# Cross-attention and feed-forward on one core: which engine empties which PSUM tile, and when P.V and the x tiles run

## Chip, core and metric

One core of a Trainium2 chip runs the whole kernel. The metric is the device time of one execution in microseconds (us), the median of several runs. PE is TensorE, DVE is VectorE, ACT is ScalarE, POOL is GpSimd and SP is SyncE.

## The reference

```python
# x (2, 2048, 512), ctx (2, 128, 512), mask (2, 1, 2048, 128), 16 heads of 32
q, k, v = layernorm(x) @ Wq.T + bq, ctx @ Wk.T + bk, ctx @ Wv.T + bv     # by heads
scores  = where(mask == 0, -1e9, q @ k.T / sqrt(32))
x = x + (softmax(scores) @ v) @ Wo.T + bo
x = x + relu(layernorm(x) @ W1 + b1) @ W2 + b2                           # W1 (512, 2048)
```

## The kernel before

The 4096 rows of x are cut into 8 blocks of 512 (two batches, four pairs), each of four tiles of 128 rows. An attention stage runs over the blocks, then a feed-forward stage over the same blocks. The first and last pair of blocks are written out, the pairs between are a loop of two blocks a turn, and x2 goes to DRAM between the stages. Large products are made of three fp32r matmuls a step: every operand is split into a high part and a low part (`three`), and a product takes four such steps.

A block of attention is 16 slots (`UNITS`), one per unit: four heads are a group (16 slots are four groups of four), and a unit is one head of a group for all 512 rows. At a group's first slot PE makes `scores` for the four units into four PSUM banks. DVE adds the mask and takes the maximum (`read_scores`, two units in a group's first slot, then one, then one). ACT takes exponentials and row sums (`exps`), DVE inverts the sum (`invert`), POOL scales (`scale`), and PE transposes the unit three slots late (`turn`, `LAG`). ACT copies the transposed tile to SBUF (`pT_out`), and PE multiplies a group's four with v (`p_v`), in the slots of `PV_SLOTS`; the result oT is split in a high part (`oT_out`, ACT) and a low part (`oT_low`, DVE).

Two PSUM banks form a ring (`RING`) that transposes of P, P.V and the transposed x tiles (`x_turn`) use in turn, in program order: `ring` makes each wait until the item two before it has left its bank. Two other banks (`JOB_BANK`) take the jobs in turn: "q" products of this block for the next groups, "q0" for the next block, and "o", the output projection of the block before. `STEPS` says which steps of which job stand in which slot. DVE empties q jobs (`q_out`) and adds o jobs to the residual (`x2_sum`); one semaphore, `job_out`, counts both.

The x of the next blocks is handled beside this: `STATS_SLOTS` (bn_stats, bn_aggr on DVE), `RSTD_SLOT` (POOL), `APPLY_SLOTS` (normalise, DVE), then `X_SLOTS` (transposes on PE, split on DVE by `x_both`), after which SP reloads the tile. Every engine runs its own list in order; DVE does the emptying of slot u - 1 (`late`) at the start of its slot u, ahead of reading scores.

Of the kernel before, what the change touches and what calls it, by code (L numbers as in the profile page):

```python
# [69 lines left out]
}  # L70
X_SLOTS = {6: 0, 8: 1, 9: 2, 10: 3}
# [27 lines left out]

class Block:  # L100
# [50 lines left out]
    def q_ready(self, c):  # L151

        if c:
            return self.job("q", c) + 1
        return N_PRO if self.first else self.prev().job("q0") + 1
# [22 lines left out]
def build(nc, x, ctxT, mask, wqT, bq, wkT, bk, wvT, bv, woT, bo, w1, b1, w2, b2, x2_dram, out):  # L178
    ctx = ExitStack()
    with ctx:  # L180
# [170 lines left out]
        def _(sp):  # L351
# [106 lines left out]
        def _(pe):  # L458
# [107 lines left out]
            job_steps(0, JOB_BANK[0], "q0", 0, 0, KC)  # L566
            pe.wait_ge(k_ready, 2)

            def attention(blk):
                for u in range(UNITS):  # L570
# [5 lines left out]
                    for kind, which, k0, k1 in STEPS[u]:  # L576
# [498 lines left out]
```

## Time and profile before

| | us |
|---|---|
| median of 3 runs | 1121.26 (1117.56 to 1121.72) |
| the profiled execution | 1115.18 |
| its span, first to last instruction | 1113.4 |
| attention stretch of it, first scores to first feed-forward product | 362.9 |

The profiled execution is shorter than the median run by 6.1 us. The span can be cut at the instants at which PE starts a group's scores; the stretches between are what the views below compare. A busy PE is not PE at its peak, since ends of matmuls are modelled; start times show the waits better.

### The profile page before, as it was taken

To read this page: it belongs to the slowest core of one execution; us is meant where nothing else is said; L and a number is where in the kernel's file an instruction comes from. 1 tells how busy PE (TensorE), PEld (TensorE's weight loads), DVE (VectorE), ACT (ScalarE), POOL (GpSimd) and SP (SyncE) were. 2 spreads that over 40 slices of the span, in tenths; PEclk is the share of its full clock that TensorE was granted. 3 is DMA by queue.
4 is the path that set the end of the run, shared out by engine and by line. 5 is a ranking of instruction groups with operands and counts; after the bars stand their busy time and mean duration, and the time that the engine had idled before them with its cause. 6 is when DMAs were issued, how large, how long until landed. Compare 5 with 4: busy or idle time off the path is not lost.

```text
span 1113.4 us, 18059 instructions
## 1 busy us (share of the span) xinstructions
PE 1070.2 (96%) x5988; PEld 850.5 (76%) x5988; DVE 520.6 (47%) x1833; ACT 392.1 (35%) x1348; POOL 332.8 (30%) x314
## 2 busy tenths in 40 slices
PE   8789999999999799999999999999999999999998
PEld 7456676666666578888888888888888888888887
DVE  6768778678787534342243233224224224323222
ACT  3678787788778611111111111111111111111110
POOL 2466556565586869510002002002002002000100
PEclk9999999999999999999999999999999999999999
DMA  9102132121422263030030012003003003002001
GB/s 331 29 21 86 58 106 67 59 95 58 143 95 87 76 189 114 1 114 1 1 102 12 0 38 75 0 3 110 0 0 113 0 0 113 0 0 75 1 1 38
DMA packets 46191, 67.09 MB, mean 60 GB/s; under 512 B 4272, under 2 KB 17072, under 8 KB 46128
## 3 DMA queue, kind: packets, MB, share of 16 engines
q1 hardware_dynamic: 45696, 66.34, 18.1%
q8 instruction: 27, 0.44, 0.2%
q14 instruction: 36, 0.29, 0.1%
q10 hardware_dynamic: 432, 0.01, 0.0%
HBM read 49.56 MB, written 16.78 MB: 60 GB/s over the span
## 4 chain that ended last, share of the span: by engine, by line
PE 72%; issue 9%; POOL 8%; DVE 6%; ACT 4%; DMA 1%; SPq 0%; POOLq 0%; DVEq 0%
PE bank L461 22%; PE bank L463 22%; PE bank L462 22%; POOL sc L961 5%; ACT sc L696 3%; DVE sc L862 2%; POOL res L948 1%; PE bank L510 1%; PE bank L489 1%; PE bank L531 1%; PE bank L521 1%; DMA wq_raw<-in_wqT 1%; ACT pT L689 1%; DVE xT_hi L768 1%; PE bank L539 1%
## 5 line engine op out<-in xcount | busy, mean ns | idle before, releaser
L737 ACT ACTIVATE h_raw<-bank,b_col 128x512 f32<-128x512 f32 x128 | 88.2, 690 | 592.7 <-PE bank L463 592.7
L892 DVE CAST h_hi<-h_raw 128x512 fp32r<-128x512 f32 x128 | 64.9, 507 | 457.0 <-ACT h_raw L737 457.0
L696 ACT ACTIVATE sc<-sc,neg_max 128x128 f32<-128x128 f32 x512 | 198.7, 391 | 78.0 <-DVE neg_max L862 76.2
L461 PE MATMUL bank<-w_chunk,h_lo 128*128 128x512 f32 x512 | 200.4, 391 | 0.0
L461 PE MATMUL bank<-xT_hi,w_chunk 128*128 128x512 f32 x512 | 199.4, 389 | 0.0
L463 PE MATMUL bank<-w_chunk,h_hi 128*128 128x512 f32 x512 | 199.3, 389 | 0.0
L463 PE MATMUL bank<-xT_hi,w_chunk 128*128 128x512 f32 x512 | 199.3, 389 | 0.0
L462 PE MATMUL bank<-w_chunk,h_hi 128*128 128x512 f32 x512 | 199.3, 389 | 0.0
L462 PE MATMUL bank<-xT_lo,w_chunk 128*128 128x512 f32 x512 | 199.2, 389 | 0.0
L961 POOL TENSOR_TENSOR sc<-sc,row_inv 128x512 f32<-128x512 f32 x128 | 137.8, 1079 | 148.9 <-DVE row_inv L851 148.9
L948 POOL TENSOR_TENSOR res<-res,b_row 128x512 f32<-128x512 f32 x32 | 45.3, 1448 | 411.1 <-DMA res<-x_between 411.1
L862 DVE CUSTOM_DVE_ANT_0 sc<-bank,mask_bias 128x128 f32<-128x128 f32 x512 | 115.2, 285 | 14.6 <-PE bank L510 13.5
L463 PEld LDWEIGHTS bank<-xT_hi,w_chunk 128*128 128x128 f32 x512 | 96.1, 188 | 20.0
L461 PEld LDWEIGHTS bank<-xT_hi,w_chunk 128*128 128x128 f32 x512 | 96.1, 188 | 19.9
L463 PEld LDWEIGHTS bank<-w_chunk,h_hi 128*128 128x128 f32 x512 | 96.1, 188 | 19.9
L462 PEld LDWEIGHTS bank<-xT_lo,w_chunk 128*128 128x128 f32 x512 | 96.1, 188 | 19.9
L462 PEld LDWEIGHTS bank<-w_chunk,h_hi 128*128 128x128 f32 x512 | 96.2, 188 | 19.5
L461 PEld LDWEIGHTS bank<-w_chunk,h_lo 128*128 128x128 f32 x512 | 96.1, 188 | 19.5
L896 DVE TENSOR_TENSOR h_lo<-h_raw,h_hi 128x512 fp32r<-128x512 f32 x128 | 100.3, 784 | 3.4
L521 PEld LDWEIGHTS bank<-ident,sc 128*128 128x128 f32 x512 | 60.8, 142 | 52.1 <-issue 13.1
L696 ACT ACTIVATION_READ_ACCUMULATOR sc<-sc,neg_max 128x1 f32 x512 | 97.0, 190 | 0.0
L521 PE MATMUL bank<-ident,sc 128*128 128x128 f32 x512 | 80.1, 280 | 8.6 <-ACT pT L689 6.4
(61 smaller groups left out, 1258.0 us busy)
## 6 DMA issues: line engine op xcount, KB each, us to landing
xn<-in_x SPq DMA_DIRECT2D x32, 256.0 KB, 2.7
res<-in_x SPq DMA_DIRECT2D x32, 256.0 KB, 2.7
x_between<-res SPq DMA_DIRECT2D x32, 256.0 KB, 2.1
w_stage<-in_w SPq DMA_DIRECT2D x32, 256.0 KB, 3.3
xn<-x_between SPq DMA_DIRECT2D x32, 256.0 KB, 2.6
res<-x_between SPq DMA_DIRECT2D x32, 256.0 KB, 3.4
out<-res SPq DMA_DIRECT2D x32, 256.0 KB, 2.2
mask_sb<-in_mask SPq DMA_DIRECT2D x8, 256.0 KB, 3.2
```

Of the source, the lines that this page charges most:

```text
L461: pe.matmul(out_ap, a_lo, b_hi, start=start, stop=False)
L462: pe.matmul(out_ap, a_hi, b_lo, start=False, stop=False)
L463: return pe.matmul(out_ap, a_hi, b_hi, start=False, stop=stop)
L489: last = pe.transpose(dst[:, w], xn[:, t, w], ident[:, :])
L521: last = pe.transpose(dst[:, t * P:(t + 1) * P], sc[:, u % DEPTH, t, :], ident[:, :])
L696: last = act.activation(sc[:, n, t, :], sc[:, n, t, :], ACT.Exp, bias=neg_max[:, n, t:t + 1], scale=-1.0, accum_out=row_sum[:, n, t:t + 1])
L737: act.activation(h_raw[:, m % 2, :], UP_BANK[m % 2][:, :], ACT.Relu, bias=b1_col[:, m:m + 1]).then_inc(relued, 1)
L862: last = dve.tensor_tensor_reduce(sc[:, u % DEPTH, t, :], S_BANK[j][:, t * KEYS:(t + 1) * KEYS], mask_bias[:, blk.b, t, :], -1.0, 3.4e38, ...
L892: dve.tensor_copy(h_hi[:, m % 2, :], h_raw[:, m % 2, :]).then_inc(hi_done, 1)
L896: dve.tensor_tensor(h_lo[:, m % 2, :], h_raw[:, m % 2, :], h_hi[:, m % 2, :].bitcast(F32), ALU.subtract).then_inc(h_ready, 1)
L948: pool.tensor_tensor(res[:, t, :], res[:, t, :], row[:], ALU.add).then_inc(biased, 1)
L961: pool.tensor_tensor(sc[:, n], sc[:, n], row_inv[:, n, :].unsqueeze(2).to_broadcast([P, 4, KEYS]), ALU.mult).then_inc(scaled, 1)
```

## The change

Four things. P.V moves from ahead of its slot's transposes to behind them (and behind an x tile), so directly ahead of the next group's scores; the ring order follows. Both halves of oT are made by DVE (`oT_both`), and q is copied out of PSUM by ACT with its bias (`q_copy`), between a slot's exponentials and its pT copy; `job_out` becomes `q_out` and `o_out`. The statistics of x are taken right after the reload, so one block ahead, and the x slots, normalisation and steps are dealt out anew. SP reloads two tiles before the first store.

```diff
-    0: [("q", 1, 0, 1)], 1: [("q", 1, 1, 4)], 2: [("q", 2, 0, 3)], 3: [("q", 2, 3, 4)],
-    4: [("o", 0, 0, 1)], 5: [("o", 0, 1, 4)], 6: [("q", 3, 0, 2)], 7: [("q", 3, 2, 3)],
-    8: [("q", 3, 3, 4)], 9: [("o", 1, 0, 2)], 10: [("o", 1, 2, 4)], 11: [("o", 2, 0, 2)],
-    12: [("o", 2, 2, 4)], 13: [("q0", 0, 0, 3)], 14: [("q0", 0, 3, 4), ("o", 3, 0, 2)], 15: [("o", 3, 2, 4)],
+    0: [("q", 1, 0, 1)], 1: [("q", 1, 1, 4)], 2: [("q", 2, 0, 2)], 3: [("q", 2, 2, 4)],
+    4: [("o", 0, 0, 1)], 5: [("o", 0, 1, 4)], 6: [("q", 3, 0, 3)], 7: [("q", 3, 3, 4)],
+    8: [("o", 1, 0, 1)], 9: [("o", 1, 1, 3)], 10: [("o", 1, 3, 4), ("o", 2, 0, 1)], 11: [("o", 2, 1, 3)],
+    12: [("o", 2, 3, 4)], 13: [("q0", 0, 0, 3)], 14: [("q0", 0, 3, 4), ("o", 3, 0, 2)], 15: [("o", 3, 2, 4)],
-X_SLOTS = {6: 0, 8: 1, 9: 2, 10: 3}
+X_SLOTS = {2: 0, 5: 1, 9: 2, 10: 3}
 PV_SLOTS = {3: 3, 7: 0, 11: 1, 15: 2}
-STATS_SLOTS = {0: 0, 1: 1, 2: 2, 3: 3}
-RSTD_SLOT = 4
-APPLY_SLOTS = {5: 0, 7: 1, 8: 2, 9: 3}
-BIAS_SLOTS = {2: 0, 5: 1, 8: 2, 11: 3}
+STATS_SLOTS = {5: 0, 9: 1, 13: 2, 14: 3}
+RSTD_SLOT = 15
+APPLY_SLOTS = {1: 0, 3: 1, 6: 2, 7: 3}
+BIAS_SLOTS = {1: 0, 5: 1, 9: 2, 12: 3}
...
-    if slot in PV_SLOTS:
-        RING.append(("pv", PV_SLOTS[slot] - (GROUPS if PV_SLOTS[slot] == GROUPS - 1 else 0)))
     RING.append(("turn", slot - LAG))
     if slot in X_SLOTS:
         RING.append(("x", X_SLOTS[slot]))
+    if slot in PV_SLOTS:
+        RING.append(("pv", PV_SLOTS[slot] - (GROUPS if PV_SLOTS[slot] == GROUPS - 1 else 0)))
...
+                reload(0)
+                reload(1)
                 if not blk.first:
+                    store(0)
                     residual(0)
+                reload(2)
+                reload(3)
...
-                    if blk.first and u == LAG:
-                        pe.wait_ge(v_ready, B)
-                    if blk.pv(u):
-                        p_v(blk, PV_SLOTS[u], late_by=int(PV_SLOTS[u] == GROUPS - 1))
                     if not (blk.first and u < LAG):
                         turn(blk, u)
                     if u in X_SLOTS:
                         t = X_SLOTS[u]
+                        if blk.first and u == min(X_SLOTS):
+                            pe.wait_ge(v_ready, B)
                         x_turn(ring(blk, "x", t), t, blk.x_no(t) + 1)
+                    if blk.pv(u):
+                        late_by = int(PV_SLOTS[u] == GROUPS - 1)
+                        p_v(blk, PV_SLOTS[u], ring(blk, "pv", PV_SLOTS[u] - late_by * GROUPS), late_by)
...
-                act.activation(oT_hi[:, of.batch, c, :], pv_bank(slot)[:, :], ACT.Copy).then_inc(oT_hi_done, 1)
+            def q_copy(job, src, c, units):
+
+                act.wait_ge(job_done, job + 1)
+                wait(act, scored, units)
+                act.activation(qT[:, c % 2, :], src[:, :], ACT.Identity, bias=bq_col[:, c:c + 1]).then_inc(q_out, 1)
...
                     exps(blk, u)
-                    if blk.pv(u):
-                        oT_out(blk, u)
+                    for kind, which, job, n in blk.jobs(u):
+                        if kind == "q":
+                            q_copy(job, JOB_BANK[n], which, blk.at(UNITS, TILES * (which - 1)))
+                        elif kind == "q0":
+                            q_copy(job, JOB_BANK[n], 0, blk.at(UNITS, TILES * (GROUPS - 1)))
                     if not (blk.first and u < LAG):
                         pT_out(blk, u)
...
+            def oT_both(blk, slot):
                 of, c = blk.pv(slot)
                 src = RING_BANK[RING.index(("pv", c - (GROUPS if c == GROUPS - 1 else 0))) % 2]
+                dve.wait_ge(pv_done, of.at(GROUPS, c + 1))
+                dve.tensor_copy(oT_hi[:, of.batch, c, :], src[:, :]).then_inc(oT_hi_done, 1)
                 dve.wait_ge(oT_hi_done, of.at(GROUPS, c + 1))
                 dve.tensor_tensor(oT_lo[:, of.batch, c, :], src[:, :],
                                   oT_hi[:, of.batch, c, :].bitcast(F32), ALU.subtract).then_inc(oT_ready, 1)
...
-            q_out(0, JOB_BANK[0], 0, 0)
+            for t in range(TILES):
+                count(t, 32)
+                mean(TILES + t, t)
```

Three places in the order of the instructions. Lines of the changed kernel are its own: L535 there is L521 of before (transposes of P), L503 is L489 (x), L544 is L531 (P.V), L524 is L510 (scores), L477 to L479 are L461 to L463, L712 is L689 (pT), L719 is L696 (exponentials), L808 and L810 make oT.

PE, first block of the loop, from slot 2's transposes (before) and from behind slot 2's x tile (after) to the scores of group B. Before:

```order
L521 MATMUL bank<-ident,sc 128x128 x4
L461 MATMUL bank<-xT_hi_65,wq_lo 128x512
L462 MATMUL bank<-xT_lo_66,wq_hi 128x512
L463 MATMUL bank<-xT_hi_65,wq_hi 128x512
L531 MATMUL bank<-pT,v_sb 32x512 x4
L519 REGISTER_ALU
L521 MATMUL bank<-ident,sc 128x128 x4
L175 REGISTER_ALU
L506 REGISTER_ALU
L510 MATMUL bank<-kT,qT 128x128 x16
```

After:

```order
L477 MATMUL bank<-xT_hi_65,wq_lo 128x512
L478 MATMUL bank<-xT_lo_66,wq_hi 128x512
L479 MATMUL bank<-xT_hi_65,wq_hi 128x512
L477 MATMUL bank<-xT_hi_65,wq_lo 128x512
L478 MATMUL bank<-xT_lo_66,wq_hi 128x512
L479 MATMUL bank<-xT_hi_65,wq_hi 128x512
L533 REGISTER_ALU
L535 MATMUL bank<-ident,sc 128x128 x4
L544 MATMUL bank<-pT,v_sb 32x512 x4
L186 REGISTER_ALU
L520 REGISTER_ALU
L524 MATMUL bank<-kT,qT 128x128 x16
```

P.V stood between the matmuls and the transposes of slot 3 and now stands between these and the scores; slot 3 has two steps where it had one.

ACT, the same block, slots 1 to 3: sc is a unit's exponentials. Before:

```order
L696 ACTIVATE sc,row_sum<-sc,neg_max 128x128 x4
L683 REGISTER_ALU
L689 ACTIVATE pT<-bank 128x512
L694 REGISTER_ALU
L696 ACTIVATE sc,row_sum<-sc,neg_max 128x128 x4
L689 ACTIVATE pT<-bank 128x512
L694 REGISTER_ALU
L696 ACTIVATE sc,row_sum<-sc,neg_max 128x128 x4
L706 REGISTER_ALU
L710 ACTIVATE oT_hi<-bank 128x512
L175 REGISTER_ALU
L689 ACTIVATE pT<-bank 128x512
```

After:

```order
L719 ACTIVATE sc,row_sum<-sc,neg_max 128x128 x4
L725 ISA
L727 ACTIVATE qT<-bank,bq_col 128x512
L706 REGISTER_ALU
L712 ACTIVATE pT<-bank 128x512
L717 REGISTER_ALU
L719 ACTIVATE sc,row_sum<-sc,neg_max 128x128 x4
L712 ACTIVATE pT<-bank 128x512
L717 REGISTER_ALU
L719 ACTIVATE sc,row_sum<-sc,neg_max 128x128 x4
L725 REGISTER_ALU
L727 ACTIVATE qT<-bank,bq_col 128x512
```

The oT_hi copy of slot 3 is gone; a qT copy stands in slot 1 and another in slot 3, each ahead of the pT copy of its slot.

DVE, the start of the same block, up to the first read of scores (sc with neg_max). Before:

```order
L792 TENSOR_TENSOR oT_lo<-bank,oT_hi 128x512
L784 ISA
L785 REGISTER_ALU
L786 TENSOR_TENSOR res<-bank,res 128x512
L856 ISA
L175 REGISTER_ALU
L859 ISA
L862 ISA sc,neg_max<-bank,mask_bias 128x128
```

After:

```order
L808 CAST oT_hi<-bank 128x512
L810 TENSOR_TENSOR oT_lo<-bank,oT_hi 128x512
L800 ISA
L801 REGISTER_ALU
L802 TENSOR_TENSOR res<-bank,res 128x512
L872 ISA
L186 REGISTER_ALU
L875 ISA
L878 ISA sc,neg_max<-bank,mask_bias 128x128
```

The cast to oT_hi is added ahead of oT_lo; the residual sum and the reads of scores follow as before.

## Rows read from the trace of the kernel before

**Rows 1.** The page: busy us, share of the span, instructions.

```profile
PE 1070.2 (96%) x5988; PEld 850.5 (76%) x5988; DVE 520.6 (47%) x1833; ACT 392.1 (35%) x1348; POOL 332.8 (30%) x314
```

**Rows 2.** Busy time by stretch: its bounds, its us, each engine busy.

```profile
21.49:70.35 48.86, 38.45 (x292) 25.31 (x292) 32.42 (x172) 32.63 (x143) 25.35 (x26) 0.97 0.23 71
...
203.56:250.09 46.53, 41.85 (x337) 30.32 (x336) 34.43 (x176) 35.66 (x149) 25.36 (x23) 1.00 0.23 74
...
sum 268.35, PE 250.47 PEld 181.94 DVE 204.90 ACT 213.41 POOL 160.26; mean PE 41.74 PEld 30.32 DVE 34.15 ACT 35.57 POOL 26.71
...
338.70:384.37 45.67, 38.27 (x318) 27.05 (x317) 34.19 (x177) 36.14 (x150) 30.59 (x31) 0.96 0.24 79
...
384.37:1113.40 729.03, 724.97 (x3262) 600.38 (x3260) 236.03 (x406) 104.90 (x160) 110.02 (x100) 1.00 0.13 42
```

**Rows 3.** The same view, the four groups of block 3.

```profile
159.19:169.57 10.38, 9.84 (x82) 7.19 (x81) 9.02 (x47) 8.62 (x38) 3.94 (x4) 1.00 0.26 77
169.57:180.25 10.68, 9.85 (x83) 7.05 (x82) 8.67 (x43) 8.90 (x38) 7.67 (x9) 1.00 0.15 50
180.25:192.41 12.16, 10.90 (x91) 7.80 (x90) 10.48 (x47) 9.04 (x38) 6.17 (x6) 1.00 0.28 87
192.41:203.56 11.15, 11.15 (x87) 8.29 (x86) 5.99 (x39) 8.98 (x38) 7.57 (x7) 1.00 0.29 97
```

**Rows 4.** Waits: engine, its instruction <- releaser: us in total, times, longest.

```profile
DVE oT_lo L792 <- ACT oT_hi L710: 48.7, 31, 9.9
...
PE bank L531 <- ACT pT L689: 16.1, 18, 3.5
...
PE bank L489 <- DVE xT_lo L775: 7.3, 8, 1.2
```

**Rows 5.** Timeline of PE: start, us, instruction, count, [idle before <- releaser].

```profile
36.80 0.60 PE L521 MATMUL bank<-ident,sc 128*128 128x128 f32 x4
37.33 0.39 PE L510 MATMUL bank<-kT,qT 32*128 32x128 f32 x4
...
157.05 0.40 PE L462 MATMUL bank<-wo_lo,oT_hi 128*128 128x512 f32 x1
157.29 0.40 PE L463 MATMUL bank<-wo_hi,oT_hi 128*128 128x512 f32 x1
157.61 1.06 PE L531 MATMUL bank<-pT,v_sb 128*32 128x512 f32 x8
158.61 0.65 PE L521 MATMUL bank<-ident,sc 128*128 128x128 f32 x4
...
167.98 1.06 PE L531 MATMUL bank<-pT,v_sb 128*32 128x512 f32 x8 [0.54 <-ACT pT L689]
...
188.85 0.65 PE L489 MATMUL bank<-ident,xn 128*128 128x128 f32 x4 [0.87 <-DVE xT_lo L775]
```

**Rows 6.** Timeline of ACT, the first three units of block 3.

```profile
161.66 0.40 ACT L696 ACTIVATE sc<-sc,neg_max 128x128 f32<-128x128 f32 x1 [1.76 <-DVE neg_max L862]
...
163.22 0.58 ACT L689 ACTIVATE pT<-bank 128x512 f32<-128x512 f32 x1
...
167.26 0.58 ACT L689 ACTIVATE pT<-bank 128x512 f32<-128x512 f32 x1
```

**Rows 7.** Timeline of DVE at the start of block 3.

```profile
159.38 0.69 DVE L792 TENSOR_TENSOR oT_lo<-bank,oT_hi 128x512 fp32r<-128x512 f32 x1 [2.95 <-ACT oT_hi L710]
159.98 0.68 DVE L786 TENSOR_TENSOR res<-bank,res 128x512 f32<-128x512 f32 x1
160.69 0.29 DVE L862 CUSTOM_DVE_ANT_0 sc<-bank,mask_bias 128x128 f32<-128x128 f32 x1
```

**Rows 8.** Groups of instructions by line: busy us, mean ns of one, idle before.

```profile
L737 ACT ACTIVATE h_raw<-bank,b_col 128x512 f32<-128x512 f32 x128 | 88.2, 690 | 592.7 <-PE bank L463 592.7
...
L689 ACT ACTIVATE pT<-bank 128x512 f32<-128x512 f32 x128 | 74.7, 583 | 7.6 <-PE bank L521 6.8
...
L768 DVE CAST xT_hi<-bank 128x512 fp32r<-128x512 f32 x32 | 21.5, 671 | 0.0
```

More of the change, by code:

```diff
@@ L149, in x_no, with q_no, o_no, bank_free @@
         return self.at(TILES, TILES + t)
[L151 to L155, printed above, removed]
+    def q_no(self, c):
+        return self.at(GROUPS, c)
+    def o_no(self, t):
+        return self.at(TILES, t - TILES)
+    def bank_free(self, kind, which):
+        order = [x[:2] for x in self.jobs()]
+        n = order.index((kind, which))
+        done = order[:max(n - 1, 0)]
+        q_count = sum(k != "o" for k, _ in done) - (n == 0 and (self.first or self.prev().first))
+        o_count = sum(k == "o" for k, _ in done) - (n == 0 and not self.first and not self.prev().first)
+        return self.q_no(1) + q_count, self.o_no(0) + o_count
     def pv(self, slot):
@@ L400, in attention, with reload @@
                         load_chunk(m)
-                if not blk.first:
-                    store(0)
-                for t in range(TILES):
+                def reload(t):
                     sp.wait_ge(x_done, blk.x_no(t) + 1)
@@ L407, in attention @@
                     sp.dma_start(xn[:, t, :], src).then_inc(in_x[t], 16)
+                reload(0)
+                reload(1)
                 if not blk.first:
+                    store(0)
                     residual(0)
+                reload(2)
+                reload(3)
+                if not blk.first:
                     for t in range(1, TILES):
@@ L463, in three, with job_steps @@
                 return pe.matmul(out_ap, a_hi, b_hi, start=False, stop=stop)
-            def job_steps(job, dst, kind, which, k0, k1, blk=None):
-                if k0 == 0:
-                    wait(pe, job_out, job - 1)
+            def job_steps(dst, kind, which, k0, k1, blk=None):
                 tok = slice(which * P, (which + 1) * P)
@@ L522, in turn, with p_v @@
                 last.then_inc(turned, 1)
-            def p_v(blk, c, late_by=0):
-                dst = ring(blk, "pv", c - late_by * GROUPS)
+            def p_v(blk, c, dst, late_by=0):
                 of = blk.prev() if late_by else blk
@@ L584, in attention @@
                             pe.wait_ge(x_out, blk.x_no(TILES - 1) + 1)
-                        job_steps(blk.job(kind, which), JOB_BANK[blk.bank(kind, which)], kind, which, k0, k1, blk)
+                        if k0 == 0:
+                            q_count, o_count = blk.bank_free(kind, which)
+                            wait(pe, q_out, q_count)
+                            wait(pe, o_out, o_count)
+                        job_steps(JOB_BANK[blk.bank(kind, which)], kind, which, k0, k1, blk)
                     if blk.first and KV_SLOTS.get(u) == "k":
@@ L729, in _ @@
                 pT_out(end, u)
-            oT_out(end, LAG)
             def feed_forward(n, last_block=False):
@@ L756, in mean @@
                 dve.wait_ge(counted, done + 1)
-                wait(dve, normed, done - t)
+                wait(dve, normed, done + 1 - TILES)
                 dve.sem_inc(passed, 1)
@@ L873, in attention @@
                         read_scores(blk, 4 * c + ahead)
-                    if u in STATS_SLOTS:
-                        count(STATS_SLOTS[u], blk.at(16, 32))
+                    if u in STATS_SLOTS and not blk.last:
+                        count(STATS_SLOTS[u], blk.at(16, 48))
                     if not (blk.first and u == 0):
                         invert(*blk.unit(u - 1))
-                    if u in STATS_SLOTS:
-                        mean(blk.at(TILES, TILES + STATS_SLOTS[u]), STATS_SLOTS[u])
+                    if u in STATS_SLOTS and not blk.last:
+                        mean(blk.at(TILES, 2 * TILES + STATS_SLOTS[u]), STATS_SLOTS[u])
                     if u in APPLY_SLOTS:
@@ L886, in _ @@
             late(Block(PAIRS - 1, 1, last=True), UNITS - 1)
-            oT_low(end, LAG)
+            oT_both(end, LAG)
             def h_hi_out(g, m):
@@ L988, in _ @@
             make_bias(blocks_first[0])
+            rstds(2)
             def attention(blk):
@@ L1014, in attention @@
                         make_weights(LATE_W[u], LATE_W[u] + 1)
-                    if u == RSTD_SLOT:
-                        rstds(blk.at(1, 2))
+                    if u == RSTD_SLOT and not blk.last:
+                        rstds(blk.at(1, 3))
                     if u == min(BIAS_SLOTS) and blk.b == 1 and blk.prev().first:
```

46 lines of the change are left out of this document (18 added, 28 removed).

## The prediction

> **What bounds the kernel now.** I read the page's busy shares first: PE is at 96% [rows 1]. A share over the whole span hides the stages, so the second view is busy time by stretch [rows 2]. The feed-forward stretch, from 384.37 to the end, has PE busy 724.97 of 729.03 us; the diff changes nothing that runs in it, so nothing is to be had there. All the room lies in the attention stretch before it: 48.86 us for block 0, 268.35 for the six blocks 1 to 6 (one of them 46.53, the others 44.4 in the mean), 45.67 for block 7 and its tail. I read one steady block, block 3, in its four groups of four slots [rows 3]: 10.38 (A, slots 0 to 3), 10.68 (B), 12.16 (C) and 11.15 us (D), 44.37 together. PE is busy all of D, but misses 0.54 us in A, 0.83 in B and 1.26 in C. By start times, which show more than modelled ends, its waits are 0.6, 1.1 and 1.7 us. ACT is busy 8.6 to 9.0 us in every group: it is the second bound, and nearly as tight.
>
> The table of waits and the timeline name the stalls [rows 4, 5]. PE waits for ACT's copy pT before P.V (16.1 us over 18 times, 0.54 of it at 167.98), for DVE's xT_lo before an x tile (7.3 us, 8 times; 0.87 at 188.85, the third of three x tiles in slots 8 to 10). DVE in turn stands 48.7 us in 31 waits for ACT's oT_hi, because one bank is emptied by two engines one behind the other.
>
> The handoff between groups matters as much. From scores at 159.19, DVE's first read is at 160.69, 1.50 later, after oT_lo and the residual sum [rows 7]. ACT's exponentials begin at 161.66, 0.97 behind that; a unit (four exponentials and a pT copy) takes (167.26 - 163.22) / 2 = 2.02 us, so the third copy ends 6.18 us after the first exponential [rows 6]. PE then starts P.V at 167.98, 0.14 behind, and the next scores 1.59 later [rows 5]. That chain, 1.50 + 0.97 + 6.18 + 0.14 + 1.59 = 10.38, is exactly group A: it is set by the loop DVE, ACT, PE and not by PE's work.
>
> **The change, part by part, for one steady block.**
>
> (1) P.V behind the transposes of its slot. Before, P.V takes 1.00 us to the next instruction and the transposes behind it 0.59; it starts 0.32 behind the last matmul's start, where 0.24 is the usual step, which adds about 0.1. Four transposes between a full matmul and scores cost 0.53 [rows 5]. P.V directly ahead of scores is nowhere in the trace. If it hands over after 1.00, as to transposes, a slot costs 0.53 + 1.00 = 1.53 for 1.69 before: 0.16 saved, 31 times. The bounds: below, the scores could start while P.V's last results still come out, as the transposes at 37.33 let them 0.07 before their own 0.60 are over; with a third of P.V's 1.06 overlapped it is 0.7. Above, 1.1, its own length and a little. I take 1.00, the row it is nearest to. The Trainium skill (TensorEngine Tiling (Array Packing), Key Properties) says that a change of tiling mode drains the engine. P.V uses columns and scores rows of the array in fours, so by that rule 1.00 stands and 0.7, the overlap case below, doesn't; the trace agrees as far as it goes, with 0.53 for transposes ahead of scores. In exchange the pT copy has one more cover, which removes the wait at P.V in group B; but where the ring of two banks makes the transposes themselves wait for the previous pT (slots 3 and 11, since an x tile stood in the slot before), they now stand in the chain with P.V behind them.
>
> (2) DVE empties the oT bank alone. The cast is 0.67 us by L768's row (same shape, PSUM to fp32r) [rows 8], to which the 0.69 us subtraction waits for it; ACT's copy goes. DVE starts about 1.2 us behind P.V, 0.2 behind scores, and ends both at 1.5, when scores are readable anyway. So in B, C and D the first read stays at 1.5: the cast is covered by scores. In A the residual sum of tile 3 stands behind it too, and the first read goes to 0.2 + 0.69 + 0.61 + 0.70 = 2.2. The Trainium skill (Perfetto Trace Analysis, Optimizing Scalar/DVE Operations) puts the access overhead of a PSUM operand at about 125 ns on DVE and 51 ns on ACT, so it speaks against this move; the rows have it as 0.67 against 0.58 us a copy, 0.1 x 4 a block, and the sum by it would differ by less than that.
>
> (3) q on ACT. DVE loses 4 x 0.745; ACT gains 4 copies, each about 0.60 of pitch (L737, with a bias, is 690 ns against 583 for a pT copy of pitch 0.48 [rows 8]; bounds 0.5 to 0.7). The copy stands between the exponentials and the pT copy, so it delays pT: q1 (slot 1) in group A and q0 (slot 14) in D lie ahead of the pT that P.V needs; q2 and q3 come in a group's last slot, covered by ACT's wait of 1.76 for the next reads [rows 6]. They wait for jobs that PE ended earlier.
>
> (4) x one block ahead. Statistics (0.69 + 0.18 each) leave slots 0 to 3 and land in 5, 9, 13, 14, rstd in slot 15, x tiles in 2, 5, 9, 10. The two x tiles that stood alone no longer wait for normalisation, and only the pair in 9 and 10 is left. SP takes stores after two reloads; a reload lands some 3 us on and is counted three slots later: nothing. Four more statistics in the prologue, 3.6 us on DVE, end near 22.0, before the first scores can be read near 23.0: nothing, or 0.5 at most.
>
> The groups then follow. **A**: 2.2 + 0.97 + 6.18 + 0.6 + 0.14 = 10.1 to the transposes of slot 3, + 0.53 + 1.00 = 11.6, for 10.4 before: 1.2 lost. **B**: its stalls (1.1) and 0.16 go, one step of three matmuls is added (0.70: the pitch is 0.24 at 157.05 [rows 5], and 3,262 records in 729.03 us give 0.22 [rows 2]): 10.68 - 1.1 - 0.16 + 0.7 = 10.1; the pT chain allows 8.8 + 1.0 = 9.8. **C**: 12.16 less stalls 1.7, 0.16 and one x tile (0.45) is 9.9, plus a new wait: the transposes of slot 10 need pT of slot 9, out 1.5 + 0.97 + 4.1 + 0.14 = 6.7 us after scores where PE comes at 6.0, so 10.6. **D**: 11.15 - 0.7 (a step fewer) - 0.16 = 10.3, and its chain with the q0 copy gives 10.4. Sum 42.7 for 44.4: 1.7 us a block. The expected cover of 3.4 us of stalls is thus half spent in group A.
>
> For the whole: blocks 1 to 6, 6 x 1.7 = 10.2. Block 0 has no output projection; its chain-bound groups stay, and the one like C gains 1.5. Block 7: A -1.2, B +0.6, C +1.5, the tail unchanged (bounds 1 either way): 0.9. Together 12.6 us. Against the profiled execution's own 1115.18 us that is 1102.6. The three timed runs have a median 6.1 us above it; adding that, I forecast **1108 us**.
>
> **The rivals.** *No change by the old x wait*: the third x tile still waits for the second in slots 9 and 10, because DVE comes to it late. Its price is C's gain, 1.5 x 8 = 12 us less: 1120. For: 0.87 at 188.85 is such a pair, at the same distance. Against: the statistics and normalisation that kept DVE there are elsewhere, and it should be free at 5.5 us after scores, done at 6.8, before PE asks. *Slower by the handoff*: the first read of scores moves back in all four groups, since DVE now has 1.36 us of oT work where it had 0.69. From 2.2 us everywhere the block is 11.6 + 10.6 + 11.2 + 11.0 = 44.4, no gain; from there every further 0.1 us costs 0.4 a block, and at 2.9 it is +2.8 x 7 = 20 us: 1141. For: DVE's order is fixed, and its slack before the cast is only 0.1 us in B. Against: its load falls by 0.3 us a block and scores are readable only at 1.5. *P.V and scores overlap*: 0.12 to 0.3 us more in 31 slots, 4 to 10 us: 1099 to 1104. *The change doesn't do what it says*: q copies wait on PE in ACT's queue and hold the exponentials behind them. The jobs end some 2 us before ACT comes; it would take group A's 0.6 twice, 1113.
>
> **How the numbers follow.** Forecast as worked out 0.52; overlap 0.15; x wait 0.13; q copies in the way 0.12; slower handoff 0.08. The range leaves out the handoff case's far end and the last bit of overlap: 1099 to 1120. A measurement of this kernel can tell about 0.5% (5.6 us) from none, so below 1115.7 counts as faster: the forecast, the overlap, and half of the q case, with some taken off for medians that differ by 4 us between runs: 0.70. Within 0.5%: 0.22. Slower: 0.08.
>
> **What would show it.** Right: groups of about 11.6, 10.1, 10.6 and 10.4 us between scores; DVE's wait for ACT's oT_hi gone; PE idle ahead of the transposes of slot 3 for about 1.4 us behind ACT's pT; first reads 2.2 us behind scores in A and 1.5 elsewhere; P.V to scores 1.0 us. Wrong: group A at or under 10.4 (then ACT's q copy or the sum doesn't stand in the chain), an xT_lo wait of a microsecond left in slot 10, or reads later than 2 us in B to D.

## The result, and the profile after

The changed kernel takes 1101.98 us in the median (1101.18 to 1102.72, 4 runs) against 1121.38 before; the ratio is 0.983, 95% interval 0.981 to 0.986. The time lies in the forecast's range (1099 to 1120), 6 us under its middle. Between the medians lie 19.4 us, where the forecast had 13. The two profiled executions, 1102.26 and 1115.18 us, are 12.9 apart; from that side the forecast was 12.6.

The page of the changed kernel, busy shares first: the shares hardly move ([rows 1] before), since the work is the same and only waits went.

```profile
PE 1070.0 (97%) x5988; PEld 856.9 (78%) x5988; DVE 520.9 (47%) x1833; ACT 389.1 (35%) x1348; POOL 332.6 (30%) x314
```

Busy time by stretch, cut at the scores of each block, with the granted clock behind the engines. The first row is block 0, the fourth block 3, the fifth block 4, the eighth block 7 with its tail, the ninth the feed-forward stage:

```profile
21.63:71.72 50.09, 40.01 (x292) 26.59 (x293) 31.93 (x173) 33.95 (x145) 26.51 (x26) 0.90 0.22 72
71.72:114.44 42.72, 42.40 (x341) 32.11 (x337) 33.69 (x175) 34.23 (x147) 25.14 (x24) 0.95 0.20 63
114.44:156.80 42.36, 40.94 (x341) 30.55 (x337) 34.29 (x176) 35.08 (x150) 25.32 (x24) 1.00 0.26 82
156.80:199.19 42.39, 40.95 (x340) 30.56 (x337) 34.24 (x176) 35.10 (x150) 25.32 (x24) 1.00 0.26 82
199.19:242.33 43.14, 40.98 (x340) 30.55 (x336) 34.28 (x176) 35.08 (x150) 25.32 (x24) 1.00 0.23 80
242.33:284.70 42.37, 40.92 (x340) 30.56 (x336) 34.23 (x176) 35.10 (x150) 25.32 (x24) 1.00 0.24 81
284.70:327.07 42.37, 41.10 (x340) 30.55 (x336) 34.29 (x176) 35.09 (x150) 30.52 (x30) 1.00 0.44 132
327.07:370.49 43.42, 38.03 (x321) 27.26 (x317) 32.04 (x170) 35.39 (x151) 30.15 (x31) 0.95 0.27 86
370.49:1100.50 730.01, 726.02 (x3262) 601.30 (x3260) 237.41 (x408) 104.34 (x159) 112.42 (x102) 1.00 0.13 42
```

Against [rows 2]: blocks 1 to 6 take 255.35 us for 268.35; block 7 43.42 for 45.67; block 0 is 1.2 longer, the feed-forward stage 1.0 longer, and the first scores start 0.1 later. Together 12.9 us.

The groups of block 3, which answer to [rows 3]:

```profile
156.80:168.28 11.48, 10.45 (x88) 7.58 (x84) 8.11 (x43) 9.34 (x41) 7.22 (x8) 1.00 0.27 94
168.28:178.29 10.01, 10.01 (x88) 7.68 (x84) 9.37 (x45) 8.43 (x37) 4.85 (x5) 1.00 0.17 55
178.29:188.83 10.54, 10.14 (x90) 7.46 (x86) 9.30 (x46) 9.30 (x40) 5.83 (x6) 1.00 0.26 77
188.83:199.19 10.36, 10.36 (x87) 7.84 (x84) 7.46 (x43) 8.03 (x36) 7.41 (x7) 1.00 0.33 102
```

They were forecast at 11.6, 10.1, 10.6 and 10.4. Group A is longer than before (10.38), the other three are shorter. PE misses 1.03 us in A, 0.40 in C, and is busy all of B and D. In B, C and D the first read of scores comes 1.50 us behind their start, as forecast.

The table of waits, for [rows 4]: DVE no longer waits for an oT_hi of ACT, but 41.3 us for P.V itself. PE's waits for xT_lo before an x tile are gone, and a wait of x tiles for ACT's pT is new.

```profile
DVE oT_hi L808 <- PE bank L544: 41.3, 25, 8.7
...
PE bank L503 <- ACT pT L712: 13.9, 15, 2.4
...
PE bank L535 <- ACT pT L712: 5.2, 5, 1.7
...
PE bank L544 <- ACT pT L712: 3.0, 3, 2.0
```

Timelines of group A, to be read beside [rows 5 to 7]. DVE (block 3's scores start at 156.80): cast, subtraction and residual sum, then the first read, 2.06 us behind scores where it was 1.50.

```profile
156.93 0.69 DVE L808 CAST oT_hi<-bank 128x512 fp32r<-128x512 f32 x1 [2.11 <-PE bank L544]
157.65 0.69 DVE L810 TENSOR_TENSOR oT_lo<-bank,oT_hi 128x512 fp32r<-128x512 f32 x1
158.26 0.68 DVE L802 TENSOR_TENSOR res<-bank,res 128x512 f32<-128x512 f32 x1
158.86 0.28 DVE L878 CUSTOM_DVE_ANT_0 sc<-bank,mask_bias 128x128 f32<-128x128 f32 x1
```

ACT: the first exponential 0.96 behind that read; the q1 copy, 0.57 to the next start, stands ahead of the pT copy at 163.96; that of the next unit ends at 166.57.

```profile
159.82 0.40 ACT L719 ACTIVATE sc<-sc,neg_max 128x128 f32<-128x128 f32 x1 [2.14 <-DVE neg_max L878]
...
163.39 0.68 ACT L727 ACTIVATE qT<-bank,bq_col 128x512 f32<-128x512 f32 x1
163.96 0.59 ACT L712 ACTIVATE pT<-bank 128x512 f32<-128x512 f32 x1
...
165.98 0.59 ACT L712 ACTIVATE pT<-bank 128x512 f32<-128x512 f32 x1
```

PE: the x tile of slot 2 has waited 1.03 us for a pT, transposes start 0.13 behind the last pT, P.V 0.59 behind them, and the next scores at 168.28, 0.99 behind P.V.

```profile
164.68 0.66 PE L503 MATMUL bank<-ident,xn 128*128 128x128 f32 x4 [1.03 <-ACT pT L712]
166.70 0.65 PE L535 MATMUL bank<-ident,sc 128*128 128x128 f32 x4
167.29 1.06 PE L544 MATMUL bank<-pT,v_sb 128*32 128x512 f32 x8
```

The chain of the prediction is there link by link: 2.06 + 0.96 + 6.75 (6.18 and a q copy of 0.57) + 0.13 + 0.59 + 0.99 = 11.48.

### The profile page after: what moved, and what is told of

Read it like the earlier page. It is cut to its first block, busy times and chain, and to the rows that moved or that the text cites. A ratio compares the mean times of both kernels' runs of the same rounds, so it can differ in the third digit from the quotient of the medians.

```text
span 1100.5 us, 18077 instructions
## 1 busy us (share of the span) xinstructions
PE 1070.0 (97%) x5988; PEld 856.9 (78%) x5988; DVE 520.9 (47%) x1833; ACT 389.1 (35%) x1348; POOL 332.6 (30%) x314
## 4 chain that ended last, share of the span: by engine, by line
PE 89%; ACT 6%; DVE 3%; issue 2%; DVEq 0%; POOL 0%; ACTq 0%; POOLq 0%
PE bank L477 25%; PE bank L479 25%; PE bank L478 25%; ACT sc L719 4%; PE bank L535 3%; PE bank L544 3%; PE bank L524 3%; PE bank L503 3%; ACT pT L712 1%; DVE sc L878 1%; PE bank L561 1%; PE bank L552 1%; DVE oT_hi L808 0%; DVE wq_lo L832 0%; ACT qT L727 0%
## 5 line engine op out<-in xcount | busy, mean ns | idle before, releaser
L719 ACT ACTIVATE sc<-sc,neg_max 128x128 f32<-128x128 f32 x512 | 198.7, 393 | 68.9 <-DVE neg_max L878 68.9
L477 PE MATMUL bank<-w_chunk,h_lo 128*128 128x512 f32 x512 | 200.4, 391 | 0.0
L477 PE MATMUL bank<-xT_hi,w_chunk 128*128 128x512 f32 x512 | 199.9, 390 | 0.0
L479 PE MATMUL bank<-xT_hi,w_chunk 128*128 128x512 f32 x512 | 199.5, 390 | 0.0
L479 PE MATMUL bank<-w_chunk,h_hi 128*128 128x512 f32 x512 | 199.3, 389 | 0.0
L479 PEld LDWEIGHTS bank<-xT_hi,w_chunk 128*128 128x128 f32 x512 | 96.4, 188 | 20.1
L477 PEld LDWEIGHTS bank<-xT_hi,w_chunk 128*128 128x128 f32 x512 | 96.4, 188 | 19.9
L479 PEld LDWEIGHTS bank<-w_chunk,h_hi 128*128 128x128 f32 x512 | 96.1, 188 | 20.0
L477 PEld LDWEIGHTS bank<-w_chunk,h_lo 128*128 128x128 f32 x512 | 96.2, 188 | 19.5
L478 PEld LDWEIGHTS bank<-w_chunk,h_hi 128*128 128x128 f32 x512 | 96.2, 188 | 19.4
L719 ACT ACTIVATION_READ_ACCUMULATOR sc<-sc,neg_max 128x1 f32 x512 | 98.5, 192 | 0.0
L535 PEld LDWEIGHTS bank<-ident,sc 128*128 128x128 f32 x512 | 63.2, 143 | 29.8 <-ACT pT L712 14.1
L535 PE MATMUL bank<-ident,sc 128*128 128x128 f32 x512 | 79.2, 279 | 7.3 <-ACT pT L712 5.2
```

The costliest lines, as they stand in the source:

```text
L477: pe.matmul(out_ap, a_lo, b_hi, start=start, stop=False)
L478: pe.matmul(out_ap, a_hi, b_lo, start=False, stop=False)
L479: return pe.matmul(out_ap, a_hi, b_hi, start=False, stop=stop)
L535: last = pe.transpose(dst[:, t * P:(t + 1) * P], sc[:, u % DEPTH, t, :], ident[:, :])
L719: last = act.activation(sc[:, n, t, :], sc[:, n, t, :], ACT.Exp, bias=neg_max[:, n, t:t + 1], scale=-1.0, accum_out=row_sum[:, n, t:t + 1])
```

## The experiments

The same cut at the scores, from the start times in each run's profile, in us. "Rest" is the time to the first scores and the feed-forward stage. Medians are of the timed executions; the kernel before had 1120.5, 1118.9 and 1119.1 beside the three sets of runs, so each is best read by its ratio.

| run | A | B | C | D (block 3) | block 0 | block 4 | block 7 | rest | median | ratio (95%) |
|---|---|---|---|---|---|---|---|---|---|---|
| before | 10.37 | 10.68 | 12.16 | 11.15 | 48.87 | 46.53 | 45.66 | 750.5 | 1121.4 | 1 |
| changed | 11.48 | 10.01 | 10.53 | 10.36 | 50.09 | 43.14 | 43.42 | 751.6 | 1102.0 | 0.983 (0.981 to 0.986) |
| x ahead alone | 10.45 | 10.46 | 10.76 | 10.45 | 51.73 | 44.73 | 44.52 | 751.3 | 1106.6 | 0.989 (0.986 to 0.992) |
| P.V last alone | 10.25 | 11.60 | 12.00 | 10.99 | 51.23 | 46.64 | 46.49 | 752.8 | 1123.2 | 1.003 (1.001 to 1.004) |
| P.V last and x ahead | 10.81 | 10.48 | 11.04 | 10.30 | 50.77 | 46.17 | 44.91 | 752.5 | 1109.6 | 0.992 (0.989 to 0.995) |
| changed, P.V first | 10.95 | 10.37 | 10.68 | 10.96 | 51.74 | 43.75 | 45.03 | 752.5 | 1109.8 | 0.990 (0.988 to 0.992) |
| changed, oT_hi on ACT | 11.53 | 10.09 | 10.53 | 10.36 | 50.33 | 42.49 | 44.70 | 751.3 | 1102.7 | 0.984 (0.982 to 0.985) |
| changed, q on DVE | 10.91 | 10.57 | 11.14 | 10.30 | 48.43 | 44.04 | 43.97 | 751.6 | 1104.8 | 0.987 (0.985 to 0.990) |
| changed, old x schedule | 10.92 | 10.94 | 11.40 | 11.01 | 50.46 | 44.45 | 44.67 | 752.1 | 1115.2 | 0.997 (0.995 to 0.998) |
| sum behind reads | 10.92 | 10.01 | 10.53 | 10.36 | 50.19 | 42.70 | 42.86 | 750.7 | 1101.3 | 0.984 (0.981 to 0.987) |
| and q1 on DVE | 10.35 | 10.01 | 10.53 | 10.36 | 50.20 | 42.53 | 42.30 | 751.3 | 1098.1 | 0.982 (0.980 to 0.984) |
| and weights behind | 10.35 | 10.04 | 10.53 | 10.36 | 52.06 | 42.63 | 42.33 | 750.8 | 1096.1 | 0.980 (0.977 to 0.982) |

**The kernel before, a second time.** No edit.

> The kernel before, unchanged, profiled a second time. Its profiled execution was 1115.2 us and its timed runs 1117.6 to 1121.7, while the changed kernel's agree with its profile within 0.5. If something varies from run to run in it (a stall of the instruction supply, or a lowered clock that falls on work), this profile shows it by the block: blocks 1 to 6 of 44.2 to 44.7 us with one or two longer, or block 0 or 7 longer than 48.9 and 45.7.

Measured: 1119.64 us over 10 timed runs (1116.16 to 1122.06), ratio 1.001, 0.999 to 1.003. The profiled execution was again one of the shortest, and its blocks 1 to 7 agree with the first profile within 0.13 us; block 4 has its extra 2.2 us again, so that stall is no chance. Block 0 differs, 49.84 for 48.87, and all of it lies in its second group, which had a lowered clock here and none there:

```profile
37.33:47.66 10.33, 7.12 (x70) 4.76 (x69) 8.03 (x44) 8.60 (x39) 6.72 (x9) 1.00 0.11 28
...
37.18:48.48 11.30, 8.37 (x70) 5.48 (x69) 7.87 (x44) 8.86 (x39) 7.59 (x10) 0.85 0.07 25
```

What varies with the time is the granted clock, which each execution comes with: in one set of 19 executions of this kernel 1114.97 us had a mean clock of 0.997, 1122.98 had 0.986, and those between follow roughly. The first profile of before, at 0.997, was thus a lucky one, and the 6 us from it to the median were not an offset to carry over.

**P.V last, alone, on the kernel before.**

```diff
-    if slot in PV_SLOTS:
-        RING.append(("pv", PV_SLOTS[slot] - (GROUPS if PV_SLOTS[slot] == GROUPS - 1 else 0)))
     RING.append(("turn", slot - LAG))
     if slot in X_SLOTS:
         RING.append(("x", X_SLOTS[slot]))
+    if slot in PV_SLOTS:
+        RING.append(("pv", PV_SLOTS[slot] - (GROUPS if PV_SLOTS[slot] == GROUPS - 1 else 0)))
...
-                    if blk.pv(u):
-                        p_v(blk, PV_SLOTS[u], late_by=int(PV_SLOTS[u] == GROUPS - 1))
                     if not (blk.first and u < LAG):
                         turn(blk, u)
                     if u in X_SLOTS:
                         t = X_SLOTS[u]
                         x_turn(ring(blk, "x", t), t, blk.x_no(t) + 1)
+                    if blk.pv(u):
+                        p_v(blk, PV_SLOTS[u], late_by=int(PV_SLOTS[u] == GROUPS - 1))
```

> The kernel before with one part of the change alone: P.V and its place in the ring go behind the transposes of the slot. Theory (a group's length is set by the chain scores, first read, exponentials, pT, P.V): 0.16 us a slot is saved where PE is the bound, but where the chain is the bound little comes of it, since P.V hands over later and the residual sum of tile 3 then pushes the first reads of group A to about 2.2 us. Groups A to D of block 3 about 10.5, 10.4, 12.0 and 11.0 us for 10.38, 10.68, 12.16 and 11.15, so 0.3 to 0.5 us a block: about 3 us faster than before, ratio near 0.997. Rival (the place of P.V is the main gain): 8 us or more, ratio 0.993 or less.

Measured: slower, 1.003. A, C and D came as worked out (10.25, 12.00, 10.99); B was 11.60 for 10.4. PE's timeline in B: the x tile of slot 6 waits 0.92 us for its normalisation, and P.V 0.52 for that tile's low half, because in the new ring the x tile is what stood two items before P.V.

```profile
180.49 0.65 PE L489 MATMUL bank<-ident,xn 128*128 128x128 f32 x4 [0.92 <-DVE xn L763]
182.15 0.65 PE L521 MATMUL bank<-ident,sc 128*128 128x128 f32 x4 [0.31 <-ACT pT L689]
183.32 1.06 PE L531 MATMUL bank<-pT,v_sb 128*32 128x512 f32 x8 [0.52 <-DVE xT_lo L775]
```

So P.V last costs something unless the x tiles come earlier. Neither theory had this.

**x ahead, alone, on the kernel before.** The new tables `STEPS`, `X_SLOTS`, `STATS_SLOTS`, `RSTD_SLOT`, `APPLY_SLOTS`, `BIAS_SLOTS`, SP's order and the prologue's statistics; the engines and P.V's place as before. Two things come along: the changed kernel's split of `job_out` in `q_out` and `o_out`, and its place for the first wait for v. The lines below are a cut.

```diff
-X_SLOTS = {6: 0, 8: 1, 9: 2, 10: 3}
+X_SLOTS = {2: 0, 5: 1, 9: 2, 10: 3}
...
-STATS_SLOTS = {0: 0, 1: 1, 2: 2, 3: 3}
-RSTD_SLOT = 4
-APPLY_SLOTS = {5: 0, 7: 1, 8: 2, 9: 3}
+STATS_SLOTS = {5: 0, 9: 1, 13: 2, 14: 3}
+RSTD_SLOT = 15
+APPLY_SLOTS = {1: 0, 3: 1, 6: 2, 7: 3}
```

> The kernel before with the new x schedule and steps alone: P.V ahead of the transposes, the high half of oT on ACT, q on DVE. Theory (chain): the first read of scores stays at 1.5 to 1.6 us in all groups, since P.V starts 1.59 ahead of scores, and no q copy stands in ACT's chain; group A 10.4, B 10.4 to 10.6, C 10.7, D 10.5 us: 42.1 a block, level with the changed kernel (42.4), and about 1104 with what the start and the tail lose: most of the gain comes from this part by itself. Rival (the four parts only pay together, as P.V last alone did not): 1110 or more.

Measured: the steady groups as written, 42.12 us together, 0.3 shorter than the changed kernel's. The total, 1106.6, lies between the theory and the rival, 4.6 us over the changed kernel's: 1.6 of it in block 0, 1.6 in block 4, 1.1 in block 7. In a steady block the x schedule is the whole gain (44.37 to 42.12; the other three parts without it give 44.27, in the run with the old x schedule below), and the other three together give 0.3 of it back; they earn their place at the ends and in block 4. The tables of this part, steps, x tiles, statistics and SP's order, were only changed together; which of them carries it was not tried.

**P.V last and x ahead**, the engines as before.

> The changed kernel without its two changes of engine: P.V last and x ahead, the high half of oT on ACT, q on DVE. Theory: as the run with q on DVE, since oT on ACT or DVE made no difference: groups 10.9, 10.5, 11.1 and 10.3 us, 1104 to 1107. Rival (the halves of oT on two engines cost when DVE also has q): B and C 0.3 or more longer than those, 1109 or more.

Measured: groups 10.81, 10.48, 11.04 and 10.30, as expected; the median is 1109.6, 2.6 over the expected upper end. That is the rival's time, but not by its mechanism, since B and C are no longer than expected. Beside the run with q on DVE (below), block 0 is 2.3 us longer, block 4 2.1 (46.17, of which 14.32 in group A) and block 7 0.9. Two kernels with the same steady block and different totals say that the steady block is not all that counts here.

**The changed kernel with one part undone.** First P.V ahead of the transposes again, in the ring too:

```diff
...
+                    if blk.pv(u):
+                        late_by = int(PV_SLOTS[u] == GROUPS - 1)
+                        p_v(blk, PV_SLOTS[u], ring(blk, "pv", PV_SLOTS[u] - late_by * GROUPS), late_by)
                     if not (blk.first and u < LAG):
                         turn(blk, u)
...
```

> The changed kernel with P.V ahead of the transposes again. Theory: the changed kernel's groups are 11.48, 10.01, 10.54 and 10.36 us. Here the transposes leave the chain of group A (11.1), and B, C and D pay 0.16 for the switches of tile shape and B some 0.3 for the pT wait (10.5, 10.6, 10.5): about 0.4 us a block slower, 1104 to 1106 us. Rival (P.V last carries the gain): 1110 or more.

Measured: 1109.84, nearer to the rival. A, B and C came within 0.2 us of what was worked out, D at 10.96 for 10.5: I had left the q0 copy, which stands in D's chain, out of the sum with the longer handoff (1.50 + 0.97 + 6.18 + 0.57 + 0.14 + 1.59 = 10.95). Blocks 0 and 7 lose 1.6 us each on top.

Then the high half of oT copied by ACT:

```diff
+                    if blk.pv(u):
+                        oT_out(blk, u)
...
-                dve.wait_ge(pv_done, of.at(GROUPS, c + 1))
-                dve.tensor_copy(oT_hi[:, of.batch, c, :], src[:, :]).then_inc(oT_hi_done, 1)
```

> The changed kernel with the high half of oT copied by ACT again, the low half by DVE. Theory: ACT's copy is 0.59 and ends 0.8 us behind scores, DVE's subtraction at 1.5, when scores can first be read: the same length of every group within 0.1 us, 1101 to 1104 us, although DVE shows its idle time before oT_lo again. Rival (the handoff between two engines on one bank is what cost the time): 0.5 us a block or more, 1106 or more.

Measured: 1102.65, within the noise of the changed kernel, although this wait is back and longer than before (48.7 us in [rows 4]):

```profile
DVE oT_lo L823 <- ACT oT_hi L733: 64.7, 32, 10.8
```

In the steady groups DVE's idle time costs nothing, since scores can't be read any earlier. Block 7 is 1.3 us longer, nearly all of it in its last group (12.68 for 11.48), and block 4 0.65 shorter.

Then q on DVE:

```diff
-                        if kind == "q":
-                            q_copy(job, JOB_BANK[n], which, blk.at(UNITS, TILES * (which - 1)))
...
+                    elif kind == "q":
+                        q_low(job, JOB_BANK[n], which, blk.at(UNITS, TILES * (which - 1)))
```

> The changed kernel with q emptied by DVE again. Theory: group A loses the 0.6 us of the q1 copy from its chain (10.9), but the q2 and q3 jobs of slots 3 and 7 then stand between oT and the first reads of scores on DVE, whose start goes from 1.5 to 2.2 us behind scores: B 10.6 and C 11.2. Sum about 0.7 us a block slower, 1105 to 1108 us. Rival (ACT is the bound, so its q copies cost): faster than the changed kernel by 3 us or more.

Measured: 1104.76 and the groups within 0.1 us of what was written. DVE at the start of group B (scores at 167.19): the q2 job between oT and the first read, which comes 2.13 us behind scores.

```profile
167.33 0.69 DVE L806 CAST oT_hi<-bank 128x512 fp32r<-128x512 f32 x1 [1.11 <-PE bank L544]
168.05 0.69 DVE L808 TENSOR_TENSOR oT_lo<-bank,oT_hi 128x512 fp32r<-128x512 f32 x1
168.66 0.74 DVE L795 TENSOR_SCALAR qT<-bank,bq_col 128x512 f32<-128x512 f32 x1
169.32 0.28 DVE L881 CUSTOM_DVE_ANT_0 sc<-bank,mask_bias 128x128 f32<-128x128 f32 x1
```

Last the old x schedule, with the other three parts. `STEPS`, `BIAS_SLOTS`, the prologue's statistics and SP's order go back too and are left out of the lines below:

```diff
...
+X_SLOTS = {6: 0, 8: 1, 9: 2, 10: 3}
...
+STATS_SLOTS = {0: 0, 1: 1, 2: 2, 3: 3}
+RSTD_SLOT = 4
+APPLY_SLOTS = {5: 0, 7: 1, 8: 2, 9: 3}
...
```

> The changed kernel with the x schedule of before: statistics in slots 0 to 3, x tiles in slots 6, 8, 9 and 10, the steps and SP's order as before. Theory: group C has three x tiles again and waits for xT_lo, 11.5 us or more for 10.5; D has ten steps, 11.0; A 11.1, B 10.5: about 1.6 us a block slower, 1110 to 1115 us; this is the largest of the four parts. Rival (the parts on PSUM carry the gain): 1106 or less.

Measured: 1115.19, groups 10.92, 10.94, 11.40, 11.01: of the four parts this one is worth most, 13 us, and the rival falls. B is 0.4 longer than written: P.V waits 0.52 us again for the low half of slot 6's x tile, as with P.V last alone. Block 4 (44.45) has next to none of its extra length here.

**Beyond the change.** Group A is set by its chain, so two of its links were taken out. First the residual sum:

```diff
-                        late(*blk.unit(u - 1))
+                        late(*blk.unit(u - 1), sums=(u != 0))
                     for ahead in READS[j]:
                         read_scores(blk, 4 * c + ahead)
+                    if u == 0 and not blk.first:
+                        late_sums(*blk.unit(u - 1))
```

> The changed kernel with one thing new: in a block's first slot DVE reads the first two units of scores ahead of the residual sum of tile 3. Theory: the first read of group A goes from 2.2 to 1.5 us behind scores, and since the chain sets this group, it is 10.8 for 11.5 us; 7 blocks: 4 to 5 us faster, 1097 to 1098. Rival (group A is bound elsewhere): no change, 1102.

Measured: group A 10.9, as written, in blocks 3, 5, 6 and 7; but the median is 1101.3, 0.7 us less and not 4 to 5. Block 6 took 44.40 for 42.37: in slot 5 DVE waits 3.08 us for the reload of x's first tile, which on SP stands behind six weight loads of 256 KB.

```profile
300.95 0.70 DVE L774 BATCH_NORM_STATS2 stats<-xn 128x6 f32<-128x512 f32 x1 [3.08 <-DMA xn<-x_between]
```

In the changed kernel that reload was issued at 293.24 and landed 6.2 us later, 1.0 us ahead of its use. Here the block began 2.05 us earlier, but the reload was issued 0.44 us later and took 7.2 us, so the block found it late.

Then the q1 job alone back on DVE:

```diff
-                        if kind == "q":
+                        if kind == "q" and which > 1:
+                            if which == 2:
+                                act.wait_ge(q_out, blk.q_no(1) + 1)
```

> The changed kernel with the residual sum of tile 3 behind the first reads and also the q1 job alone emptied by DVE, whose copy on ACT (0.5 to 0.6 us) stands in group A's chain. Theory: group A at 10.3 us, near PE's own 10.1: 1.2 us a block, 8 us, about 1094. Rival: with one of them gone the other is covered, 1097 to 1098.

Measured: group A 10.35, as written; 1098.1 us, since block 6 kept a wait of 2.1 us and block 0 gave nothing. That is the rival's time, but not its mechanism: both links came out of the chain.

And the weights behind that tile:

```diff
                 reload(0)
+                if blk.before_last():
+                    for m in range(STAGE):
+                        load_chunk(m)
                 reload(1)
```

> The changed kernel with the residual sum of tile 3 behind the first reads, the q1 job emptied by DVE, and in block 6 the six weight loads on SP behind the reload of x's tile 0 where they stood ahead of it. Theory: block 6 had 42.67 us without the last edit, with 2.1 us of DVE waiting in slot 5 for that tile; now 41.3, so 1.4 us less than that run: 1096 to 1097, and some 5 us under the changed kernel. Rival (the wait moves to POOL, which then lacks the weights): block 6 stays at 42.5 or more.

Measured: block 6 at 41.21, 1096.07 us in the median of 5 (1095.46 to 1097.60), ratio 0.980, 0.977 to 0.982. It is the fastest kernel of this study, 5.9 us under the changed one, although block 0 took 52.06 us for 50.09, with a granted clock of 0.68 in its third group where the changed kernel had 0.82.

## Why the prediction was right, and where it was not

**The steady block** was the prediction's core: 42.7 us forecast, 42.4 measured, each group within 0.15; 2.0 us saved for 1.7. The chain gave group A its loss of 1.1 (forecast 1.2), and the three runs with a link taken out or put in (sum behind the reads, q1 on DVE, q on DVE) moved the groups by what the link costs. One detail was misplaced: the wait in A was foreseen ahead of slot 3's transposes, 1.4 us. It stands ahead of the x tile in slot 2, 1.03 us, which in the ring needs the bank of a pT that the q1 copy delays. The group's length is the same, since the transposes of slot 3 still start 0.13 behind the third pT copy. So too in C: 0.40 us ahead of slot 9's x tile, where 0.7 was foreseen ahead of slot 10's transposes.

**Part 1**, P.V to scores, was taken as 1.00 and is 0.99 or 1.00 wherever the clock is full; the overlap rival falls. That is in line with the Trainium skill (TensorEngine Tiling (Array Packing), Key Properties), by which a change of tiling mode drains the engine. Behind the last two groups of block 0, with the lowered clock, the step took 1.86. Its 0.16 a slot was the right size, as C and D show with P.V last alone, and the wrong account: P.V last lengthened group B by 0.9 when alone, and undone from the changed kernel it costs 8 us, with 3 of them at the two ends.

**Part 2** was costed at nothing because scores cover it. The run with ACT's copy shows that for the steady groups; in the last group it is worth 1.2 us. In A the first read came at 2.06 for 2.2.

**Part 3** was costed at 0.60 a copy in the chain and is 0.57 (a copy lasts 0.68 us on ACT). The Trainium skill (Perfetto Trace Analysis, Optimizing Scalar/DVE Operations) puts the overhead of a PSUM operand lower on ACT than on DVE; the rows agree, 0.68 us on ACT for 0.74 on DVE. But what decides is in which queue the copy stands in front of what.

**Part 4** held, and its rival, the old wait between the two x tiles of slots 9 and 10, fell: PE's waits for xT_lo are gone from the table. The step "a reload lands some 3 us on: nothing" had the size wrong in block 6, 6.2 us; it cost nothing there by a margin of 1.0 us, which was gone when the block started earlier.

**The ends** were mis-sized, and the misses cancel. From profile to profile, blocks 1 to 6 gained 13.0 us for 10.2, block 0 lost 1.2 where it was to gain 1.5, block 7 gained 2.2 for 0.9, and the feed-forward stage lost 1.0 where nothing was to change. That the sum, 12.9, is near the 12.6 is in part luck.

In block 0 the first group is 0.5 longer and the second 0.5 shorter, the group like C gained 0.5 for 1.5, and the last group grew from 10.58 to 12.33 us, at a granted clock of 0.78 for 0.99. Its stretch and its P.V, before and after:

```profile
59.77:70.35 10.58, 7.12 (x69) 5.08 (x68) 5.28 (x38) 8.49 (x37) 8.01 (x9) 0.99 0.09 26
...
68.77 1.06 PE L531 MATMUL bank<-pT,v_sb 128*32 128x512 f32 x8 [3.46 <-ACT pT L689]
```

```profile
59.39:71.72 12.33, 9.10 (x72) 6.15 (x69) 7.00 (x42) 8.76 (x37) 8.00 (x8) 0.78 0.07 22
...
69.86 1.93 PE L544 MATMUL bank<-pT,v_sb 128*32 128x512 f32 x8 [2.03 <-ACT pT L712]
```

Link by link, the first read comes 2.42 us behind scores for 1.62, because the scores themselves take 2.03 us where 1.10 is usual; the third pT copy ends 6.75 behind the first exponential for 6.17, by the q0 copy; and P.V starts 1.86 ahead of the next scores, for 1.58 with the transposes between, and for 1.00 at full clock. So the lowered clock costs about 1.7 us in this group (0.80 and 0.86) and the q0 copy 0.58, and P.V's new place gives 0.58 back. The forecast let this block's chain-bound groups stay as they were: it counted neither the q copy in their chain nor the clock. The run with q on DVE, with 10.17 us at 0.96 for this group and 48.43 for the block, takes away both and can't tell them apart; the two profiles of the kernel before can, with 11.30 for 10.33 us in a group of one and the same program, with the clock at 0.85 and at 1.00.

The stage behind shows the same. Its first product starts at 370.49 and its seventh 2.44 us later, where before it was 1.45: all of its 1.0 us.

```profile
384.37 0.48 PE L461 MATMUL bank<-xT_hi,w_chunk 128*128 128x512 f32 x1
...
385.82 0.39 PE L461 MATMUL bank<-xT_hi,w_chunk 128*128 128x512 f32 x1
```

```profile
370.49 0.78 PE L477 MATMUL bank<-xT_hi,w_chunk 128*128 128x512 f32 x1
...
372.93 0.40 PE L477 MATMUL bank<-xT_hi,w_chunk 128*128 128x512 f32 x1
```

Block 7's surplus is its last group with the tail, which was taken as unchanged and went from 12.58 to 11.48. With P.V ahead again it is 13.01, with ACT's oT copy 12.68, and with both 12.92 (x ahead alone, whose q on DVE changes nothing here: 11.48 in the run with that part undone). Either handoff undone takes the gain away, so the two don't add.

Block 4 gained 3.4 for 1.7. Before, ACT had a gap there for which the profile names no wait, when the loop's second turn began; a late supply of instructions is a guess that no run here tests.

```profile
208.84 0.40 ACT L696 ACTIVATE sc<-sc,neg_max 128x128 f32<-128x128 f32 x1 [1.51 <-issue]
```

With x ahead alone DVE has such a gap there, and group A of block 4 is 2.3 us over that of block 3:

```profile
204.72 0.29 DVE L894 CUSTOM_DVE_ANT_0 sc<-bank,mask_bias 128x128 f32<-128x128 f32 x1 [1.57 <-issue]
```

The extra length of that group is 0 with oT_hi on ACT, 0.7 in the changed kernel, 2.0 in the kernel before and 3.5 us with P.V last and x ahead, where the clock was lowered from about 210 on too (0.55 granted from 210 to 212). Why it differs was not tried.

**The offset** of 6.1 us from the profiled execution to the median was carried over to the changed kernel and wasn't there: its profile and its median agree within 0.3. That is the step that put the forecast 6 us too high. (The sum itself gives 1102.6 + 6.1 = 1108.7, not 1108.) The two profiles were not alike either: before's had a mean clock of 0.997, the changed kernel's 0.990. Before's own executions spread over 8 us with the clock. At the same mean clock of 0.994, before takes 1116.9 to 1119.5 and the changed kernel 1101.2 and 1101.7, some 16 us apart. So the change is worth more than the 12.6 that the steps gave. Which waits make the clock fall, and by how much each, stays open.

## What to carry to other kernels

Write the loop between the engines as a sum of links from start to start; where it equals the stretch's length, only its links count, and 65 us of another engine's idle time cost nothing but 1.2 us in the last group, where nothing covered them. A handoff that is moved changes who stands two places ahead in a shared ring of banks, so look at every neighbour's wait before taking such a move for a saving. Size the ends by themselves, and compare a timed median with timed medians, not with one profile.

## What the runs showed that was not expected

- Waiting can cost a second time. In block 0 of the changed kernel PE was busy 0.9 of the 4 us from 50 to 54, and from 56 to 62 the granted clock was 0.50, its 1.2 GHz level; the scores in it took 2.03 us for 1.10. The rows of PE:

```profile
59.39 2.09 PE L524 MATMUL bank<-kT,qT 32*128 32x128 f32 x32
61.42 0.91 PE L535 MATMUL bank<-ident,sc 128*128 128x128 f32 x4
```

- The execution time of one and the same kernel goes with the mean granted clock: 1115.0 us at 0.997, 1123.0 at 0.986.
- When the loop's second turn began, ACT or DVE stood 1.3 to 1.6 us with no wait that the profile names, in five of the profiles; group A of block 4 was 12.42 and 12.54 us in the two profiles of the kernel before, and in another order of the same work no longer than elsewhere.
